# Attention scores computed one step ahead of the weighted sums instead of two

**Profiler page.** The page is one execution under the profiler, slowest core; times in us unless marked ns, Lnnn a source line. Parts: engine busy times, 40 slices in busy tenths (PEclk is TensorE's granted clock), DMA queues, the critical chain, the costliest instruction groups (busy, mean ns, idle before and its releaser), DMA issues.

```text
span 374.2 us, 5297 instructions
## 1 busy us (share of the span) xinstructions
PE 328.6 (88%) x1984; PEld 130.2 (35%) x1984; DVE 189.7 (51%) x465; ACT 258.6 (69%) x296; POOL 55.4 (15%) x54
## 2 busy tenths in 40 slices
PE   0599299999289999999998999998999999999944
PEld 0446123232023443323322422343344332443632
DVE  1848822849846322426285273344454543345493
ACT  2546289688449876878899586887678799687200
POOL 4206300107000000220400022200202200022020
PEclk9999669999779999999999999999999999999976
DMA  7706862000670540017307100270047010001002
GB/s 220 243 0 123 197 155 92 1 2 2 42 228 14 134 92 2 0 39 188 115 0 192 37 14 2 67 188 2 15 101 172 17 56 2 0 16 42 2 0 85
DMA packets 15541, 27.10 MB, mean 72 GB/s; under 512 B 7696, under 2 KB 9360, under 8 KB 15120
## 3 DMA queue, kind: packets, MB, share of 16 engines
q1 hardware_dynamic: 15120, 25.58, 26.9%
q10 hardware_dynamic: 192, 0.52, 0.8%
q0 software_dynamic: 192, 0.52, 0.7%
HBM read 6.96 MB, written 2.10 MB: 24 GB/s over the span
## 4 chain that ended last, share of the span: by engine, by line
PE 74%; DVE 14%; ACT 4%; SPq 3%; DMA 3%; issue 2%; DVEq 0%; ACTq 0%
PE ps L1155 31%; PE ps L1137 20%; PE ps L964 8%; PE ps L1000 4%; PE ps L1004 3%; SPq L299 3%; PE ps L1013 3%; DVE pv_scaled L821 2%; PE ps L982 2%; ACT probs L611 2%; DMA probs<-in_x_dram 2%; DVE pv_T L811 1%; PE ps L956 1%; PE ps L990 1%; DMA k_stack<-parts 1%
## 5 line engine op out<-in xcount | busy, mean ns | idle before, releaser
L611 ACT ACTIVATE probs<-ps 128x1024 f32<-128x1024 f32 x256 | 239.5, 1051 | 70.7 <-PE ps L1137 70.5
L1155 PE MATMUL ps<-probs,v_cur 128*32 128x512 f32 x1024 | 138.7, 615 | 4.1 <-DVE pv_T L811 3.8
L1137 PE MATMUL ps<-q_stack,k_stack 64*128 64x512 f32 x512 | 98.4, 460 | 7.6 <-DMA k_stack<-parts 7.1
L1137 PEld LDWEIGHTS ps<-q_stack,k_stack 64*128 64x128 f32 x512 | 41.2, 189 | 119.5 <-ACT probs L611 89.9
L1155 PEld LDWEIGHTS ps<-probs,v_cur 128*32 128x32 f32 x1024 | 20.5, 108 | 52.8 <-issue 38.1
L964 PE MATMUL ps<-xn_T,wqk_T 128*128 128x512 f32 x64 | 34.0, 663 | 1.7 <-ACT xn_T L547 1.7
L821 DVE TENSOR_TENSOR pv_scaled<-pv_T,pv_inverse 32x256 f32<-32x256 f32 x64 | 33.9, 529 | 1.2
L811 DVE STREAM_TRANSPOSE pv_T<-ps 128x512 f32<-128x512 f32 x16 | 11.4, 715 | 44.8 <-PE ps L1155 44.8
L492 POOL TENSOR_TENSOR squares<-parts 128x1024 bf16<-128x1024 f32 x6 | 11.4, 1895 | 92.6 <-DVE parts L866 92.6
L503 POOL TENSOR_TENSOR late<-ffn_tmp 128x512 f32<-128x512 f32 x7 | 8.9, 1275 | 106.2 <-DVE ffn_tmp L753 106.2
L866 DVE TENSOR_SCALAR parts<-ps,demod 128x512 fp32r<-128x512 f32 x12 | 8.9, 742 | 30.7 <-PE ps L964 28.3
(11 more groups left out here) (118 smaller groups left out, 218.3 us busy)
## 6 DMA issues: line engine op xcount, KB each, us to landing
q_stack<-parts SPq DMA_DIRECT2D x60, 128.0 KB, 2.8
k_stack<-parts SPq DMA_DIRECT2D x60, 128.0 KB, 3.0
x_res<-in_x_dram SPq DMA_DIRECT2D x3, 1024.0 KB, 5.0
out_dram<-late SPq DMA_DIRECT2D x8, 256.0 KB, 2.6
probs<-in_x_dram SPq DMA_DIRECT2D x2, 512.0 KB, 6.8
styles<-in_cond_dram SPq DMA_DIRECT2D x2, 256.0 KB, 5.8
q_stack<-parts ACTq DMA_DIRECT2D x4, 128.0 KB, 5.2
k_stack<-parts POOLq DMA_DIRECT2D x4, 128.0 KB, 5.8
```

The source lines that it names most:

```text
L611: nc.scalar.activation(probs[:, at:at + 2 * BANK], ps[:, bank:bank + 2, :].rearrange("p a n -> p (a n)"), ACT.Exp, scale=SCALE).then_inc(e ...
L1137: ins = nc.tensor.matmul(ps[:, 2 * (i % S_BUFS) + tile, :], k_stack[rows, a, h, kt * P:(kt + 1) * P], q_stack[rows, a, h, qh * BANK:(qh + ...
L1155: ins = nc.tensor.matmul(ps[j * HEAD_W:(j + 1) * HEAD_W, PV_BANK, :], v_cur[:, a, kt, j, :], probs[:, at:at + BANK], start=(kt == 0), stop ...
```

**Old kernel.**

- time, median of 3 runs: 376.09 us (375.43 to 376.23)
- time of the profiled execution: 375.95 us
- span in its profile: 374.2 us
- mean granted TensorE clock: 0.954 of full speed
- PE (TensorE matmul) busy: 328.6 us, 88%
- ACT (ScalarE) busy: 258.6 us, 69%
- DVE (VectorE) busy: 189.7 us, 51%
- POOL (GpSimd) busy: 55.4 us, 15%

**Reference program.**

```
x = x * s1; x = layernorm(x)
q, k, v = x @ q_weight.T * q_dc, x @ k_weight.T * k_dc, x @ v_weight.T * v_dc * s2   (dc: demodulation by the styles)
attn = softmax(q @ k.T * scale)            (by head, 1024 x 1024)
c = (attn @ v) @ w_weight.T * w_dc + (v_flat @ u_weight.T) * u_dc
out = x_in + quant(c) @ quant(ffn_weight).T + bias
```

**Patch.** One constant changes: the distance, in steps, between the scores and the weighted sums in TensorE's program. TensorE and VectorE also enter a group of heads (`begin_group`) at g + LAG, so one step later against the sums. Numbers of buffers, the list of spare jobs and their steps, and all operations stay.

```diff
     S_BUFS = 3
     P_BUFS = 3
-    LAG = 2
+    LAG = 1
     PV_BANK, SPARE = 2 * S_BUFS, 2 * S_BUFS + 1
```

**Predicted.** ScalarE's exponentials were taken to bound steps without spare jobs, TensorE those with them. Six gaps at 0.48 us (2.9 us, less something) plus about 0.5 us at the start gave 378.8 us, range 376.8 to 381.5 us.

**Effect.** Run time went up by 1.5%.

The changed kernel took 381.44 us (median of 4 runs, 380.4 to 381.9), the kernel before 375.76 us (4 runs, 374.65 to 376.23): a ratio of 1.0152, 95% interval 1.0118 to 1.0185, so 5.7 us slower. The profiled execution took 381.9 us; its span is 380.2 us, against 374.2 us.

A forecast was written before the change was run, and what follows sets the result against it.

The forecast's parts named there:

- What bounds the loop: Attention loop: steps without a spare job are ScalarE's (1.91 us against TensorE's 1.66); those with one are TensorE's.
- What the change does to it: In the loop, sums wait for their step's second exponential; the next spare job has 0.48 us less exponentials in hand.
- nothing is lost while spare jobs come every second or third step: Attention loop, short gaps between spare jobs: claimed to cost no time.
- The long gaps: About six loop gaps of four steps or more: 0.48 us each, 2.9 us, less something for gaps half recovered.
- The start: Start of the attention loop: claimed to add about 0.5 us.
- The other side: VectorE's chains behind spare jobs start about 1.4 us sooner; if one sets the end, about 375.0 us; chance of faster 0.08.

**Why the direction was right and the size was half.**

**What bounds the loop: right.** In the attention loop, a step without a spare job (other matrix products, put between two steps) costs TensorE 1.66 us and ScalarE two exponentials, so ScalarE sets the pace; a step with a long job is TensorE's. Two numbers were wrong: 22 exponentials in 20.27 us are 1.84 us for two, not the 1.91 us that the prediction gave, and a job of conditioned rows, called 2.2 us, spans 1.99 us, as its two groups of matmuls overlap. Neither moves the sum much.

**What the change does to it: right, and it is the main cause.** With the scores one step ahead, TensorE stands at the weighted sums until the step's second exponential is done, and the score pair that this same exponential releases stands behind them in its program. Where a long job has run ScalarE dry, it restarts with the very exponentials that the next sums but one need, in place of those of the step after. With that wait alone added to the kernel before, everything else in place, the time was 380.46 us against 374.45, 1.47% more, at no lower a mean clock; the change itself measured 381.23 us beside it, 1.64% more. With the sums as late but one score pair put in front of them (one and a half steps ahead) the time was 375.17 us, no different from the kernel before. The Trainium skill, in "PSUM — Partial Sum Buffer", section "Engine vs sequencer instructions", says that matmuls start and complete in program order; the trace agrees: after the change, one exponential releases the sums and a score pair; the sums start at 73.03 us, the score pair behind them at 74.03.

**The claim that nothing is lost while spare jobs come every second or third step: wrong, and it is one of the two terms that were missing.** After a long job ScalarE restarts with an empty reserve, and TensorE runs at 1.66 us a step against its 1.84. By the third step the sums catch up with ScalarE and wait 0.21 us. In the second profile of the changed kernel, set side by side with that of the kernel before by the starts of the sums, there are 16 such waits between steps 5 and 123 of the 128, of 0.17 to 0.22 us, 3.24 us in all. Nine of them (1.92 us) stand in gaps of three steps between spare jobs, which the prediction counted as free; there are eleven such gaps. Gaps of two steps were free indeed.

**The long gaps: counted about right, priced too high.** Six gaps at 0.48 us were to cost up to 2.9 us, less something. The other seven short waits stand in four of these gaps and make 1.32 us, 0.33 us a gap; the last gap, before the end, has two more (0.39 us), and the sixth holds the stretch at the lower clock told of below. The start was to add 0.5 us, and that stays open: over the first four steps the exponentials lost 0.45 us in that profile, but in the first profile of the changed kernel they gained 0.76. The loop's start ran at a granted clock of 0.50, until 53.7 us in the profile before, but only until 51.8 and 48.9 us in these two, so the term can't be read from them.

**The clock: not in the prediction at all.** In that profile the exponentials fell behind by 5.5 us from the first step to the last: 0.45 at the start, 3.63 for all 18 short waits, 1.51 for 3.4 us at the lower clock behind step 88, less 0.12 for small shifts either way. The same wait for VectorE there, 1.91 us, had no such stretch behind it in the kernel before. That it is a loss of its own is shown in the trace; that this one wait brings it about is not: with the spare job that causes the wait moved away in both kernels, one step ahead took 377.69 us and two steps ahead 371.83, still 5.9 us apart, and the one-step profile, of an execution 1.8 us slower than that median, had a low stretch elsewhere (207.3 to 210.7 us). Over all runs the one-step kernels have the lower mean clock (0.947 to 0.959 for the change against 0.954 to 0.963 before; 0.959 to 0.963 against 0.962 to 0.971 with the job moved), but that mean also counts stretches before and after the loop, where they cost other amounts. The kernel with the wait alone lost 1.47% at 0.959 to 0.963, so the clock can't be the main cause. The Trainium skill, in "TensorE: Matmul & The Clock Gate", section "What's actually happening", has the lower level as the default, from which activity releases the engine; the stretches at 0.50 behind a wait agree. Why the one kernel falls there and the other does not stays open, and so does how the last microsecond divides between the clock and the waits.

**The other side, spare jobs and VectorE's chains starting earlier: it did not come.** With the spare jobs put back in their old place against the scores, the one-step kernel took 379.01 us, 1.01% over the kernel before, and the weight loads of its sums waited for an exponential 43 times, as in the changed kernel, against 15 before. That run says little more, since a longer wait for VectorE (3.56 us in place of 1.91) and 6.8 us at the lower clock came with it.

The sum of the prediction was 2.7 us and the measured loss 5.7 us. In the second profile, the 1.9 us of the three-step gaps and the 1.5 us of the clock make up the difference; the longer gaps took back some of it. How often executions without a profile had such stretches of the clock isn't known. That 381.44 us still lies below the upper end of the forecast's range, 381.5, is in part luck: the range was not built from either of these two losses.

**What to carry to other kernels.**

Where two producers feed each other through an engine that works in program order, look at each wait and ask what stands behind it that could already run. How far ahead the scores run counts less than what is placed first once a given exponential is done: half a step more was worth as much here as a full one, since three pairs of banks bound the rest. When a slack is used up by jobs at uneven distances, go through the distances one by one: a reserve that lasts two steps and fails in the third loses a little at every gap of three.

**What the runs showed of the hardware.**

The granted clock fell to 0.50 for 3.4 us behind a wait of 1.9 us in some kernels and not in others with the same wait: of the kernels with that wait as it was, in all three profiles with the late wait of the sums, and in neither of the two without. Behind the longer wait of 3.56 us in the kernel with the spare jobs one step later, the stretch was 6.8 us. A second stretch, around 207 us behind a wait of 1.7 us for VectorE, came and went between two profiles of the same kernel. During such a stretch a step's weighted sums took up to 1.93 us in place of 1.06, and the stretch behind step 88 set the loop back by 1.51 us, somewhat under half its length.

Matmuls of TensorE that waited for an exponential mostly started 0.05 us after the exponential's end, weighted sums (in the changed kernel) and score pairs (in the kernel before) alike.

Moving one spare job from step 86 to step 88, behind the point where VectorE must empty the weighted sums, made the kernel before 0.8% faster (371.83 against 375.25 us). VectorE's quantisation of that job had stood in front of it, and TensorE had waited 1.91 us; between the two profiles, 1.8 us of the gain come at or behind step 86, where the edit begins.
